# Counting the first pair of a graph layer inside the message stage

**Profiler page.** One profiled execution on the slowest core, in us unless ns is written; L12 is line 12 of the kernel. 1 busy time (PEld: TensorE's weight loads), 2 busy tenths in 40 slices (PEclk: granted clock), 3 DMA queues, 4 the chain that ended last, 5 costly groups with the idle time before them and its releaser, 6 DMA issues. The chain is left out here.

```text
span 1902.7 us, 35412 instructions
## 1 busy us (share of the span) xinstructions
PE 1820.8 (96%) x11170; PEld 1120.5 (59%) x11170; DVE 1124.2 (59%) x2789; ACT 853.7 (45%) x1822; POOL 340.8 (18%) x347
## 2 busy tenths in 40 slices
PE   4887999999999999999999999999999999999996
PEld 3666555555555555555544444444444478888885
DVE  7867666676666666766514444444444568555553
ACT  2567555555555555656512222222222232556562
POOL 1780000000000000000001111111111124333332
PEclk9988999999999999999999999999999999999998
DMA  7377999889999989898284555444445479324441
GB/s 216 99 129 133 327 300 318 288 289 284 292 286 288 257 305 347 328 323 306 104 338 179 190 179 188 179 179 179 179 179 182 180 232 335 111 77 122 141 135 55
DMA packets 135978, 416.70 MB, mean 219 GB/s; under 512 B 13685, under 2 KB 81611, under 8 KB 129640
## 3 DMA queue, kind: packets, MB, share of 16 engines
q1 hardware_dynamic: 90376, 255.13, 38.8%
q0 software_dynamic: 45392, 160.65, 28.8%
q10 hardware_dynamic: 144, 0.13, 0.0%
HBM read 162.27 MB, written 262.07 MB: 223 GB/s over the span
## 5 line engine op out<-in xcount | busy, mean ns | idle before, releaser
L1404 PE MATMUL bank<-parts,counts 128*128 128x512 f16 x4704 | 1158.4, 379 | 0.9 <-DVE sums L1425 0.9
L1404 PEld LDWEIGHTS bank<-parts,counts 128*128 128x128 f16 x4704 | 416.1, 97 | 358.0 <-issue 2.8
L1559 ACT ACTIVATE counts<-bank 128x392 f16<-128x392 f32 x800 | 394.7, 497 | 313.3 <-PE bank L1479 306.5
L623 DVE TENSOR_TENSOR rows<-rows,iota_lo 128x2048 bf16<-128x2048 bf16 x200 | 244.9, 1224 | 237.5 <-PE bank L1479 237.1
L1479 PEld LDWEIGHTS bank<-rows 128*128 128x128 bf16 x3200 | 229.7, 99 | 202.8 <-issue 27.6
L1479 PE MATMUL bank<-rows 128*128 128x98 bf16 x3200 | 280.5, 211 | 9.5 <-DVE rows L623 8.6
L623 DVE TENSOR_TENSOR rows<-rows,iota_hi 128x1568 bf16<-128x1568 bf16 x200 | 193.5, 968 | 0.0
L467 POOL DMA_INDIRECT first_rows<-route_rows,route_spot_i x49 | 47.8, 976 | 580.6 <-DVE tokens L458 405.0
L1419 ACT ACTIVATE middle<-bank 128x256 f32<-128x256 f32 x98 | 37.1, 380 | 187.0 <-PE bank L1404 172.2
L2187 PE MATMUL bank<-y_t,counts 128*128 128x256 f32 x480 | 114.4, 382 | 3.0 <-ACT y_t L2259 3.0
L2187 PE MATMUL bank<-h_t,counts 128*128 128x256 f32 x480 | 114.2, 381 | 0.0
(11 more groups left out here) (268 smaller groups left out, 1761.1 us busy)
## 6 DMA issues: line engine op xcount, KB each, us to landing
counts_table<-counts SPq DMA_DIRECT2D x25, 3136.0 KB, 15.0
counts<-counts_table SPq DMA_DIRECT2D x24, 3136.0 KB, 11.7
first_rows<-zero_rows POOLq DMA_DIRECT2D x3, 10530.0 KB, 59.4
second_rows<-zero_rows POOLq DMA_DIRECT2D x3, 10449.0 KB, 69.6
first_out<-zero_rows POOLq DMA_DIRECT2D x3, 10368.0 KB, 50.5
res_tile<-res_table SPq DMA_DIRECT2D x98, 128.0 KB, 7.4
first_rows<-zero_rows POOLq DMA_DIRECT2D x1, 10270.0 KB, 60.4
second_rows<-zero_rows POOLq DMA_DIRECT2D x1, 10191.0 KB, 68.1
```

Source lines behind the costliest of these rows:

```text
L623: return nc.vector.tensor_tensor(rows, k, v, ALU.is_equal)
L1404: mm = nc.tensor.matmul(acc[:, 0:2 * dim], lhs, rhs, start=s == 0, stop=s == tiles)
L1559: nc.scalar.activation(counts[:, b, :, :].rearrange("p s (o n) -> p o s n", o=2)[:, :, :, q * QUAD:(q + 1) * QUAD], bank[4 + q % 4][:, 0:Q ...
```

**Timings so far.**

| | before |
|---|---|
| time, median of 3 runs | 1903.04 us (1899.73 to 1903.38) |
| profiled execution's own time | 1904.81 us |
| its span | 1902.7 us |
| PE busy | 1820.8 us (96%) |
| DVE busy | 1124.2 us (59%) |
| ACT busy | 853.7 us (45%) |
| DVE, one step of one-hot rows | 1224 ns + 968 ns |
| from 120.5 to 173.3 us | the messages |

**Task.**

```python
src, dst = concatenate([edge_index[0], loop]), concatenate([edge_index[1], loop])
deg = segment_sum(ones, dst, N);  dis = rsqrt(deg);  norm = dis[src] * dis[dst]
for l in range(2):
    x_res = x
    h = x @ W[l]
    msg = norm[:, None] * h[src]
    agg = segment_sum(msg, dst, num_segments=N) + b[l]
    x = relu(agg + x_res @ resW + resb)
```

**Modification.** The second block no longer counts pair 0. Its one-hot rows are made by VectorE between messages 6 and 37, in four buffers (two new ones, two laid over edge arrays that are no longer read); TensorE makes its 32 quads after messages 25 to 45, in banks 6 and 7; ScalarE copies a quad two messages earlier in its own order than TensorE makes it (`AHEAD`). The copy of the keys moves ahead of the middle part. In the second block TensorE does 12 of the sum's matmuls before the first quad of pair 1, and VectorE's pairs begin at 1. The flag's small matmul goes to bank 5 and its reading from message 37 to 40.

```diff
+        FREE_AFTER = -(-tiles // 2)
+        COUNT_FOR = tiles - FREE_AFTER - 3
+        AHEAD = 2
+        ROW_BUFS = 4
+        def quads_after(t):
+            return range(*(min(max(n, 0), COUNT_FOR) * quads // COUNT_FOR for n in (t - FREE_AFTER, t + 1 - FREE_AFTER)))
+        ONEHOTS_AFTER_H = (6, 14, 16, 24, 27, 30, 33, 36)
...
+                def quad_copy(q):
+                    act.wait_ge(quad_ready, q + 1)
+                    nc.scalar.activation(
+                        counts[:, 0, :, :].rearrange("p s (o n) -> p o s n", o=2)[:, :, :, q * QUAD:(q + 1) * QUAD],
+                        quad_bank(q)[:, 0:QUAD * width].rearrange("p (n o s) -> p o s n", o=2, s=tiles), ACT.Copy).then_inc(quad_out, 1)
...
                     high(t)
+                    if keys_after_h(t) is not None:
+                        keys_copy(keys_after_h(t))
+                    for q in quads_after(t + AHEAD):
+                        quad_copy(q)
                     if t >= 1:
                         middle(t - 1)
-                    if t >= 1 and keys_after_h(t - 1) is not None:
-                        keys_copy(keys_after_h(t - 1))
...
+                def count_quad(q):
+                    r, u0 = divmod(q * QUAD, STEP)
+                    if u0 == 0:
+                        pe.wait_ge(onehots_made, r + 1)
+                    if q >= 2:
+                        pe.wait_ge(quad_out, q - 1)
+                    for u in range(QUAD):
+                        at = (u0 + u) // 2
+                        mm = nc.tensor.matmul(quad_bank(q)[:, u * width:(u + 1) * width], lo_rows[r % ROW_BUFS][:, at, :, u % 2],
+                                              hi_rows[r % ROW_BUFS][:, at, :, u % 2], start=True, stop=True)
+                    mm.then_inc(quad_ready, 1)
...
                     if t == FLAG_AFTER_H:
                         pe.wait_ge(disorder_ready, 1)
-                        nc.tensor.matmul(bank[6][:, 0:3], ones[:, :], disorder[:, :], start=True, stop=True).then_inc(ones_summed, 1)
+                        pe.wait_ge(keys_out, pairs - 1)
+                        nc.tensor.matmul(bank[5][:, 2 * P:2 * P + 3], ones[:, :], disorder[:, :], start=True, stop=True).then_inc(ones_summed, 1)
+                    for q in quads_after(t):
+                        count_quad(q)
...
-                    if t == 37:
+                    if t in ONEHOTS_AFTER_H:
+                        pair_heads(ONEHOTS_AFTER_H.index(t))
+                    if t - 1 in ONEHOTS_AFTER_H:
+                        pair_tiles(ONEHOTS_AFTER_H.index(t - 1))
+                    if t == 40:
                         flag_and_bounds()
...
+        SUMS_AHEAD = 12
...
                 def sum_pair(i, b, first, last=False):
                     pe.wait_ge(quad_out, i * quads + quads)
                     units = LAST_UNITS if last else UNITS
+                    ahead = SUMS_AHEAD if first else 0
+                    if first:
+                        sum_units(pe, b, i, i, 0, ahead, update.sums_out, update.sums_ready, first)
                     for q in range(quads):
                         if not last:
-                            build(q, i + 1, False)
-                        sum_units(pe, b, i, i, q * units // quads, (q + 1) * units // quads, update.sums_out, update.sums_ready, first,
+                            build(q, i + 1)
+                        sum_units(pe, b, i, i, ahead + q * (units - ahead) // quads, ahead + (q + 1) * (units - ahead) // quads, update.sums_out, update.sums_ready, first,
...
-                for q in range(quads):
-                    build(q, 0, True)
                 sum_pair(0, 0, True)
...
-                for i in range(4):
+                for i in range(1, 4):
                     pair(i, i % 2)
```

More of the change, by code:

```diff
@@ L608, in rows_of @@
             return table.rearrange("(t p) d -> p t d", p=P)
+        QUAD = 4
+        quads = P // QUAD
+        STEP = 16
+        steps = P // STEP
+        per_step = STEP // QUAD
         open_scope()
@@ L664, in gnn_moe_kernel, with rows_in @@
         assert 2 * pairs % BATCH == 0 and BATCH % 2 == 0
+        pair_lo = sb("pair_lo", [P, 2, STEP // 2, P, 2], BF16)
+        pair_hi = sb("pair_hi", [P, 2, STEP // 2, width, 2], BF16)
+        def rows_in(flat, values):
+            return flat.bitcast(BF16).rearrange("p (i v j) -> p i v j", v=values, j=2)
+        lo_words, hi_words = STEP * P // 2, STEP * width // 2
+        assert 2 * hi_words <= cols and lo_words <= cols
+        lo_rows = [pair_lo[:, 0, :, :, :], pair_lo[:, 1, :, :, :], rows_in(dst_sb[:, 0:lo_words], P),
+                   onehot_hi[:, :, :, :, :].rearrange("p b i v j -> p (b i v j)")[:, 0:2 * lo_words].rearrange("p (i v j) -> p i v j", v=P, j=2)]
+        hi_rows = [pair_hi[:, 0, :, :, :], pair_hi[:, 1, :, :, :], rows_in(src_sb[:, 0:hi_words], width), rows_in(src_sb[:, hi_words:2 * hi_words], width)]
         windows = onehot_lo[:, :, :, :, :].rearrange("p b s v j -> p (b s v j)").bitcast(I32)[:, 0:2 * pairs * slots].rearrange("p (t s) -> p t s", s=slots)
@@ L727, in gnn_moe_kernel @@
         middle_ready = sem("middle_ready")
+        onehots_made = sem("onehots_made")
+        quad_ready = sem("quad_ready")
+        quad_out = sem("quad_out")
         HEAD_STEPS = head_cols // HIST
@@ L753, in h_bank, with quad_bank @@
             return bank[(2, 3, 0, 1)[t % 4]]
+        FREE_AFTER = -(-tiles // 2)
[4 more added lines that the diff above has]
+            return range(*(min(max(n, 0), COUNT_FOR) * quads // COUNT_FOR for n in (t - FREE_AFTER, t + 1 - FREE_AFTER)))
+        def quad_bank(q):
+            return bank[6 + q % 2]
+        ONEHOTS_AFTER_H = (6, 14, 16, 24, 27, 30, 33, 36)
         def batch_tiles(n):
@@ L812, in _ @@
                 nc.gpsimd.tensor_scalar(odd, odd, -float(tiles), None, ALU.add).then_inc(consts_made, 1)
-                nc.gpsimd.iota(iota_hi[:, :, :], [[1, width], [0, 2]], 0, 0, allow_small_or_imprecise_dtypes=True)
+                nc.gpsimd.iota(iota_hi[:, :, :], [[1, width], [0, 2]], 0, 0, allow_small_or_imprecise_dtypes=True).then_inc(consts_made, 1)
                 link(nc.gpsimd.tensor_copy(ident_h[:, :], ident[:, :]))
@@ L1136, in flag_and_bounds @@
                     dve.wait_ge(ones_summed, 5)
-                    link(nc.vector.tensor_reduce(over[:, 0:1], bank[6][:, 0:3], AX, ALU.add))
+                    link(nc.vector.tensor_reduce(over[:, 0:1], bank[5][:, 2 * P:2 * P + 3], AX, ALU.add))
                     link(nc.vector.tensor_scalar(over[:, 0:1], over[:, 0:1], 1.0, None, ALU.min))
@@ L1148, in flag_and_bounds, with pair_heads, pair_tiles @@
                         link(nc.vector.tensor_scalar(dis_back[:, l, :], dis[:, :], power[:, 1, l:l + 1].bitcast(F32), None, ALU.mult))
+                def pair_heads(r):
+                    if r == 0:
+                        dve.wait_ge(keys_out, 1)
+                        dve.wait_ge(consts_made, 4)
+                        dve.wait_ge(packed_stored, 16)
+                    if r >= ROW_BUFS:
+                        dve.wait_ge(quad_ready, (r - ROW_BUFS + 1) * per_step)
+                    onehot_rows(lo_rows[r % ROW_BUFS], keys_t[:, 0, 1, r * STEP:(r + 1) * STEP], iota_lo, STEP, P)
+                def pair_tiles(r):
+                    onehot_rows(hi_rows[r % ROW_BUFS], keys_t[:, 0, 0, r * STEP:(r + 1) * STEP], iota_hi, STEP, width).then_inc(onehots_made, 1)
                 dve.wait_ge(dst_loaded, 16 * 3)
@@ L1383, in _ @@
                         nc.vector.tensor_tensor(gs_agg[:, :], gs_agg[:, :], bank[1][:, 0:dim], ALU.add).then_inc(column_made, 1)
-        QUAD = 4
-        quads = P // QUAD
         UNITS = 2 * (tiles + 1)
         LAST_UNITS = tiles + 1
+        SUMS_AHEAD = 12
         half_bank = 2
@@ L1453, in count_and_sum @@
             keys_copied = sem("keys_copied")
-            onehots_made = sem("onehots_made")
-            quad_ready = sem("quad_ready")
-            quad_out = sem("quad_out")
             counts_stored = [sem(f"counts_stored{b}") for b in range(2)]
-            STEP = 16
-            steps = P // STEP
-            per_step = STEP // QUAD
             keys = carve([P, 2, 2, P], BF16)
@@ L1469, in tensor, with build @@
             def tensor(pe):
-                def build(q, i, first):
+                def build(q, i):
                     r, u0 = divmod(q * QUAD, STEP)
@@ L1474, in build @@
                         pe.wait_ge(onehots_made, i * steps + (r + 1))
-                    if not (first and q < 4):
-                        pe.wait_ge(quad_out, i * quads + (q - 3))
+                    pe.wait_ge(quad_out, i * quads + (q - 3))
                     for u in range(QUAD):
@@ L1509, in vector, with rows_of_step @@
             def vector(dve):
-                def rows_of_step(r, i, b, first):
-                    if not (first and r < 2):
-                        dve.wait_ge(quad_ready, i * quads + (r - 1) * per_step)
+                def rows_of_step(r, i, b):
```

(5 more changed lines are left out.)

**Effect.** The kernel needs nearly the same time, 0.24% less.

| | before | after |
|---|---|---|
| time, median of 20 runs each | 1902.12 us (1899.73 to 1905.68) | 1898.35 us (1893.65 to 1900.31) |
| ratio after to before | | 0.9976, 95% interval 0.9970 to 0.9982 |
| profiled execution's own time | 1904.81 us | 1899.16 us |
| its span | 1902.7 us | 1897.0 us |
| message 0 to message 48 (ScalarE's high parts) | 121.56 to 172.28 us | 121.82 to 187.48 us |

The change makes the kernel 0.24% faster, some 4.6 us (0.0024 x 1902.12), where 10.5 us had been forecast; 1898.35 us lies just outside the range. Between the two profiled executions the difference is 5.7 us.

A forecast was written before the change was run, and what follows sets the result against it. TensorE, 96% busy from the first sum on, was taken to bound the kernel; 21 us off the path before it, less 10.5 us added to the message stage, gave about 10.5 us faster, 1892.5 us, range 1886 to 1898.

The forecast's parts named there:

- About 18.8 us leave the path: Start of the second block: the first sum moves from 193.88 us to near 175, pair 0's lone counting removed.
- TensorE is busy up to the block's end: First sums: three slow groups of three (1.48 us, later 0.81) get the full clock, worth about 2 us.
- The 12 early sums cover the wait for the first rows: Start of the second block: 12 sums on TensorE fill the wait for pair 1's first one-hot rows.
- The stage grows by TensorE's 6 us plus 4.5 of new waits: Message stage, 52.8 us before: 32 quads cost TensorE 6 us, new waits about 4.5, together 10.5 us more.
- VectorE and ScalarE have about 15 us spare each: Message stage: VectorE and ScalarE each about 15 us free before; afterwards all three engines have 51 to 55 us of work.
- The other side: Messages 25 to 45: copies and rows add in full, 29 us against 21 gained, 1911 us; slower chance 0.03.

**Why the prediction missed: right in what leaves the path, short in what the stage gives back.**

The kernel became 0.24% faster (1902.12 to 1898.35 us, interval of the ratio 0.9970 to 0.9982), where 10.5 us had been forecast. **The main cause of the outcome:** about 21 us left the path (19.1 of lone counting and 1.8 of slow sums), and the message stage, which took the counting in, grew by 14.9 us (51.75 to 66.68 us between TensorE's first and last message). Its three engines were part idle on average, but not where the work was put: VectorE was already busy 88% of the first 25 messages (23.8 of 26.9 us), and three of the eight steps of one-hot rows went there; behind them TensorE set the pace, and its quads came on top of its messages, with waits between the engines.

- **"About 18.8 us leave the path, since the first sum can start when the block begins": right.** From the start of the last message's high part to the first sum it was 21.6 us before (172.28 to 193.88) and 2.5 us after (187.48 to 189.96), 19.1 us less.
- **"TensorE is busy up to the block's end, so the sums run at full clock, worth 2 us": the number came, the reason did not.** A group of three took 1.48 us at a granted clock of 0.50 before and 0.81 from the start after; from the first sum to the end the spans are 1708.8 and 1707.0 us. But TensorE was not busy up to the block's end. Behind its message 44 it stood 2.25 us for VectorE's flag burst, the granted clock fell from 1.00 to 0.50 (from 182 to 185.4 us), and the last sixteen matmuls of the messages took 5.35 us (1.73 + 3.62), where sixteen at the full clock take 3.6 (7.15 for thirty-two before). These matmuls were 1.7 us slower, and the stage became 0.75 us longer by it, as is shown below. Before the sums it stood another 2.53 us, and that the clock was still 1.00 then was luck: with one step of one-hot rows instead of eight TensorE stood the same 2.53 us, the clock fell to 0.50, and the twelve sums took 4.38 us instead of 2.76. The Trainium skill, "TensorE: Matmul & The Clock Gate", Part 1, says that the low clock is the default and activity lifts it; the trace of the kernel before agrees, with 0.50 while TensorE made the lone quads in short runs between waits, and 1.00 from 198.6 us on, once it had gone into the sums at 193.9.
- **"The 12 early sums cover the wait for the first rows": right.** They took 2.76 us, and the first quad of pair 1 followed at 192.55 without a gap.
- **"The stage grows by TensorE's 6 us plus 4.5 of new waits, 10.5 in all": the step that failed.** It grew by 14.9. TensorE's own share was near the forecast: a quad holds it 0.19 us, a message between quads 0.92 instead of 0.89 us, 6.7 us in all for 32 quads and 20 messages (an estimate from these rows). That TensorE bounds messages 32 to 40 is shown from two sides: with the copies left out they still took 9.66 of 10.00 us, and with every quad's matmuls doubled they took 11.85. The mis-sized term is the rest, taken as 4.5 us from no row at all; it was about 8:
  - 4.8 us in messages 0 to 25 (26.93 to 31.75 us), more than the whole term, where TensorE has almost no quads. VectorE was busy for 23.8 of 26.9 us before and 30.5 of 31.8 after: three steps of 2.19 us did not fit into the 3.1 us that it had free. With two of the three steps left out the part was 2.4 us shorter (29.32 us), so a third step by the same rate would make 3.6 us; the other 1.2 us are open. The moved copy of the keys also lies in this part and was not tried alone.
  - 2.2 us in a ring at messages 25 to 32, shown by moving TensorE's quads ahead of its turning of the keys, which took this part from 12.98 to 10.83 us. ScalarE, at its message t, waited for the quads that TensorE makes after message t + 2; TensorE made them only after turning a key tile, and for that it waited for the key copy that ScalarE had made just before.
  - 0.75 us of low clock in messages 42 to 48: with the same 2.25 us pause but the clock at 1.00 they took 7.73 instead of 8.48 us. Waiting for the burst itself cost 1.8 us (5.95 us with its 17 instructions spread over nine messages as well), but that is hardly growth, as the same burst stood in the stage before and cost TensorE 1.6 us.

  Messages 25 to 48 grew by 10.1 us (23.79 to 33.91 us). TensorE's 29 quads there, with the slower messages, make about 6.1 us by the same estimate, the ring 2.2, the low clock 0.75 and what is new of the burst 0.2, together 9.3; the other 0.8 us are open.
- **"VectorE and ScalarE have about 15 us spare each, and after the change all three engines have 51 to 55 us of work": the spare was overstated, and it was in the wrong place.** Over the 52.8 us of the stage before, VectorE was busy for 40.5 us and ScalarE for 41.4, which leaves 12.3 and 11.4 us. After the change VectorE was busy for 54.9 us, ScalarE for 52.3 and TensorE for 59.5, its slow matmuls included. Nor does the load over the whole stage say what a piece costs: two steps of rows cost 2.4 us ahead of message 25, five steps nothing behind it, and 26 copies, some 11 us of ScalarE's time, were worth about 2.6 us.
- **The other side, a chain in full lock-step with 29 us of growth,** did not come, though the ring is a small piece of it.

Open: the other 1 us between the traces (5.7 us) and the twenty runs (4.6 us) is within what single executions vary by, as the start of the first message alone ranged from 117.3 to 121.8 us in the traces. It is also open what decides whether the clock falls behind a pause of 2 to 3 us. And it was not tried to place the one-hot rows behind message 25, where VectorE had time to spare.

**What to carry to other kernels.**

Idle time has to be counted where the work will stand, not over the whole stage: here VectorE had over 12 us free in the stage but 3.1 us in the part that took three steps of 2.19 us, and that part grew by 4.8 us. On the engine that sets the pace, moved work costs at least its own length. Then look in the order of each engine's program for rings, where A waits for B's step n + 2 and that for A's step n: a two-line reorder of such a ring gave 2.2 us of the stage, beside 5.7 us between the traces for the whole change. When a stage's end is shortened, see what the clock does across the following gap before counting the gain.

**What the runs showed of the hardware.**

- The length of a pause of TensorE did not by itself decide whether the granted clock fell to 0.50 behind it. Behind the same 2.25 us pause in the message stage it fell in the changed kernel, and it stayed at 1.00 when TensorE made its quads ahead of turning the keys. Behind 2.53 us before the first sum it stayed at 1.00 in the changed kernel and fell when VectorE made one step of one-hot rows instead of eight. Behind 2.99 us it stayed at 1.00 (quads ahead of the keys), and in both kernels with the flag's instructions spread it fell behind 3.58 us. Where it fell, twelve sums took 4.08 to 4.38 us instead of 2.76.
- A GpSimd memset of 128 x 6272 f32 (5.34 us) held up a VectorE copy of 128 x 10 f32 for 3.60 us, until the memset ended; the same copy takes 0.16 to 0.37 us otherwise. The three VectorE instructions before it, which also began after the memset did, took their usual 0.48 and 0.82 us. The Trainium skill, "GPSIMD Engine Reference", in its table's row on SBUF interfaces, says that they are shared with VectorE, with contention for VectorE instructions in a 2-port performance mode or with two SBUF inputs. The trace agrees that some instructions are stopped and others are not; but the one of 0.82 us has two SBUF inputs, and this memset did not hold it up, so for such a pair the measurement decides.
